# Causal mask by a product, exponential straight from PSUM, and another order of work in an attention stage

## The diff under test

- Copies of the identity and of the causal mask (spread over 8 heads) are made in bf16 by POOL in the experts stage.
- In lines and rope, TensorE puts the mask into the two scores' banks by a product of the two (`put_mask`, 392 columns for each bank); the scores' products are then accumulated onto it. DVE no longer adds the mask.
- In lines there is no maximum and no subtraction: ScalarE takes the exponential straight from PSUM, ahead of its copy of the queries and keys. In rope, DVE takes the maximum and subtracts it straight from PSUM.
- In lines, gathered rows are added and statistics taken at the start of a step, the norm's power on POOL comes before the line products, and DVE applies the norm ahead of the residual. The third gather is issued before the first step, the fourth after the first step's keys.
- In the experts stage, the first gathered rows are added before the last two of the shared expert's, whose banks are taken in another order, and the late weights are loaded after the third gather.
- DVE and POOL still make half of the keys' blocks each.

```diff
@@ -294,6 +294,9 @@
         meanvar = sb("meanvar", [P, LANES, 2])
         rstd = sb("rstd", [P, LANES, 2])
         half_power = sb("half_power", [P, 1])
+        ident16 = sb("ident16", [P, P], BF)
+        causal16 = sb("causal16", [P, HPC, TOK], BF)
+        masks = sem("masks")
         eps = sb("eps", [P, 1])
         one = sb("one", [P, 1])
         spare = sb("spare", [P, LANES])
@@ -456,13 +459,27 @@
                                     ALU.subtract).then_inc(s["shifted"], 1)
 
         def softmax_exp(act, s, probs, scale, i, lane):
-            act.wait_ge(s["shifted"], s.done(i, lane))
+            act.wait_ge(s["shifted"], s.done(i, lane) - TILES)
             nc.scalar.activation(probs, probs, ACT.Exp, scale=scale).then_inc(s["probs"], 1)
 
         def clear_probs(dve, probs):
 
             chain = Chain(dve, early)
             chain.link(nc.vector.memset(probs, 0.0))
+
+        def put_mask(pe, lane):
+
+            pe.wait_ge(masks, 2)
+            for g in range(2):
+                pe.matmul(bank(lane, 2 + g)[:, 0:HPC * TOK], ident16[:], causal16[:].rearrange("p h k -> p (h k)"),
+                          start=True, stop=False)
+
+        def scored(lane):
+
+            return banks(lane, 2, 2)[:, :, 0:HPC * TOK].rearrange("p g (h k) -> p g h k", h=HPC)
+
+        def by_group(ap):
+            return ap.rearrange("p (g h) k -> p g h k", g=2)
 
         def probs_turn(pe, s, probs, i, lane):
 
@@ -902,7 +919,7 @@
                 "sent", "xg_psum", "xgT", "up", "silu", "made", "madeT_psum", "madeT", "y_psum", "y")}
             xg_in = [sem(f"moe_xg_in{k}") for k in range(AHEAD)]
             y_out = [sem(f"moe_y_out{k}") for k in range(LANES)]
-            free = (1, 2, 3, 4, 5, 6, 7, 0)
+            free = (1, 0, 4, 2, 3, 5, 6, 7)
             got = [sem(f"moe_got{i}") for i in range(STEPS)]
 
             def opening(eng, front, before):
@@ -937,7 +954,7 @@
                         fetch(i + AHEAD - 1)
                     sp.wait_ge(e["y"], EARLY + i + 1)
                     sp.dma_start(y_slots[i * P:(i + 1) * P], y[:, i % LANES]).then_inc(y_out[i % LANES], 16)
-                for i in range(2):
+                for i in range(3):
                     sp.wait_ge(got[i], 16 * 2 * LANES)
                 for g in LATE:
                     load_group(sp, g)
@@ -1182,6 +1199,9 @@
                         nc.vector.tensor_copy(y[:, n % LANES], ps[:, 1, 0:D]).then_inc(e["y"], 1)
                 for t in range(EARLY, TILES):
                     add_common(t, SLOT_TILES)
+                    if t == TILES - 3:
+                        dve.wait_ge(e["y"], SLOT_TILES + t + 1)
+                        routed["add"](dve, chain, 0)
                 dve.wait_ge(e["y"], SLOT_TILES + TILES)
 
             def gpsimd(pool):
@@ -1193,6 +1213,8 @@
                 nc.gpsimd.memset(both[:, TILES], 0.0).then_inc(e["tables"], 1)
                 pads = hidden.rearrange("p f t (b s) -> p (f t b) s", b=PAIR)[:, :, TOK:SLOT]
                 nc.gpsimd.memset(pads, 0.0).then_inc(e["tables"], 1)
+                nc.gpsimd.tensor_copy(ident16[:], ident[:]).then_inc(masks, 1)
+                nc.gpsimd.tensor_copy(causal16[:], spread(causal[:], 1, HPC)).then_inc(masks, 1)
                 pool.wait_ge(e["slots"], 2)
                 pool.wait_ge(x_cleared, 16)
                 for t in range(TILES):
@@ -1244,7 +1266,7 @@
 
         def lines_stage():
             v, cut = small_buffers()
-            scores, probs, pT = v["scores"], v["probs"], v["pT"]
+            probs, pT = v["probs"], v["pT"]
             flat = cut.take([P, LANES, D])
             outer = cut.take([P, LANES, 2 * HEADS, 4, 4])
             lines = cut.take([P, LANES, 2 * HEADS, LINES])
@@ -1266,16 +1288,18 @@
 
                 def steps(nxt, cur):
                     for l in lanes(cur):
+                        if cur == 0:
+                            pe.wait_ge(room["room"], room.done(cur, l))
+                        put_mask(pe, l)
+                    for l in lanes(cur):
                         pe.wait_ge(t["kbd_lo"], t.done(cur, l))
                         pe.wait_ge(t["kbd_hi"], t.done(cur, l))
-                        if cur == 0:
-                            pe.wait_ge(room["room"], room.done(cur, l))
                         for g in range(2):
                             for b in range(PAIR):
                                 mm = pe.matmul(bank(l, 2 + g)[SLOT * b:SLOT * (b + 1), 0:HPC * TOK],
                                                v["qT"][0:LC, l, 0, SLOT * b:SLOT * (b + 1)],
                                                kbd(l)[:, b, g * HPC:(g + 1) * HPC].rearrange("p h k -> p (h k)"),
-                                               start=True, stop=True)
+                                               start=False, stop=True)
                         mm.then_inc(t["scores"], 1)
                     for l in lanes(cur):
                         pe.wait_ge(t["v"], t.done(cur, l))
@@ -1322,12 +1346,14 @@
                 def steps(nxt, cur):
                     for l in lanes(nxt):
                         norm_keep(act, s, nxt, l)
+                    for l in lanes(cur):
+                        act.wait_ge(t["scores"], t.done(cur, l))
+                        nc.scalar.activation(by_group(probs[:, l, :, 0:TOK]), scored(l), ACT.Exp,
+                                             scale=float(LINES) ** -0.5).then_inc(t["probs"], 1)
                     for l in lanes(nxt):
                         act.wait_ge(t["qk_psum"], t.done(nxt, l))
                         nc.scalar.copy(flat[:, l], bank(l, 1)[:, 0:D]).then_inc(e["qk"], 1)
                     yield
-                    for l in lanes(cur):
-                        softmax_exp(act, t, probs[:, l, :, 0:TOK], float(LINES) ** -0.5, cur, l)
                     for l in lanes(cur):
                         probs_keep(act, t, pT, cur, l)
                     yield
@@ -1357,26 +1383,20 @@
 
             def vector(dve, before):
                 need(dve, "lines")
-                clear_probs(dve, probs)
                 first, second = Chain(dve, early), Chain(dve, late_part)
 
                 def steps(nxt, cur):
                     if nxt is None:
                         all_read(dve, room, steps=STEPS - 1)
                     if nxt == 0:
-                        routed["add"](dve, first, 0)
                         norm_stats(dve, s, first, 0)
                         for l in lanes(nxt):
                             norm_apply(dve, s, nxt, l)
-                    yield
-                    for l in lanes(cur):
-                        dve.wait_ge(t["scores"], t.done(cur, l))
-                        sc = scores[:, l, :, 0:TOK]
-                        second.link(nc.vector.tensor_tensor(
-                            sc.rearrange("p (g h) k -> p g h k", g=2),
-                            banks(l, 2, 2)[:, :, 0:HPC * TOK].rearrange("p g (h k) -> p g h k", h=HPC),
-                            spread(spread(causal[:], 1, HPC), 1, 2), ALU.add))
-                        softmax_shift(dve, t, second, sc, probs[:, l, :, 0:TOK], cur, l)
+                        clear_probs(dve, probs)
+                    if nxt is not None and nxt + 1 < STEPS:
+                        routed["add"](dve, first, nxt + 1)
+                        norm_stats(dve, s, first, nxt + 1)
+                    yield
                     yield
                     for l in lanes(nxt):
                         dve.wait_ge(e["minors"], done(nxt, l))
@@ -1402,12 +1422,9 @@
                     for l in lanes(nxt):
                         block_keys(dve, t, nxt, l, 0, "kbd_lo")
                     yield
-                    if nxt is not None and nxt + 1 < STEPS:
-                        routed["add"](dve, first, nxt + 1)
-                        norm_stats(dve, s, first, nxt + 1)
+                    norm_finish(dve, s, nxt)
                     for l in lanes(cur):
                         residual(dve, t, room, second, bo1, cur, l, 1)
-                    norm_finish(dve, s, nxt)
                     if nxt is None:
                         all_read(dve, room)
 
@@ -1420,7 +1437,11 @@
                 routed["fetch"](pool, 1)
                 for l in range(LANES):
                     norm_power(pool, s, 0, l)
+                routed["fetch"](pool, 2)
                 for i in range(STEPS):
+                    if i + 1 < STEPS:
+                        for l in range(LANES):
+                            norm_power(pool, s, i + 1, l)
                     for l in range(LANES):
                         pool.wait_ge(e["qk"], done(i, l))
                         p = flat[:, l].rearrange("p (s h c) -> p s h c", s=2, c=4)
@@ -1439,11 +1460,8 @@
                         ins.then_inc(e["minors"], 1)
                     for l in range(LANES):
                         block_keys(pool, t, i, l, 1, "kbd_hi")
-                    if i < 2:
-                        routed["fetch"](pool, 2 + i)
```

(23 more changed lines are left out.)

## What the kernel has to compute

```python
# layer 1: scores of unit 6-vectors made from 2x2 minors
parts = [p1[..., i] * p2[..., j] - p1[..., j] * p2[..., i] for i, j in _PAIRS]
L / n                                     # n is the norm, clipped at 1e-12
scores = jnp.einsum('bqhc,bkhc->bhqk', L_q, JL_k) * 6.0 ** (-0.5)
scores = jnp.where(causal, scores, -jnp.inf)
attn = jax.nn.softmax(scores, axis=-1)
out = jnp.einsum('bhqk,bkhd->bqhd', attn, v).reshape(B, T, D)
return out @ W_out.T + b_out
# layer 3: rotary embedding of Q and K, then
logits = jnp.einsum('bhnd,bhmd->bhnm', Q, K) * scale
logits = jnp.where(causal, logits, -jnp.inf)
probs = jax.nn.softmax(logits, axis=-1)
# mixture of experts, layer 0
out = (shared + routed) / (N_SHARED + TOP_K)
```

## Baseline

| what | us |
|---|---|
| median of 3 runs | 738.46 (736.65 to 741.26) |
| profiled execution, its time | 736.78 |
| profiled execution, its span | 735.0 |
| PE (TensorE matmul) busy | 609.5 (83%) |
| DVE busy | 427.3 (58%) |
| ACT (ScalarE) busy | 225.4 (31%) |
| POOL busy | 168.8 (23%) |
| chain that ended last: PE / DVE / POOL / issue / ACT | 51% / 28% / 7% / 6% / 5% |

### Profiler output for the unedited kernel

The page is one execution under the profiler, slowest core; times in us unless marked ns, Lnnn a source line. Parts: engine busy times, 40 slices in busy tenths (PEclk is TensorE's granted clock), DMA queues, the critical chain, the costliest instruction groups (busy, mean ns, idle before and its releaser), DMA issues.

```text
span 735.0 us, 11236 instructions
## 1 busy us (share of the span) xinstructions
PE 609.5 (83%) x4335; PEld 444.8 (61%) x4335; DVE 427.3 (58%) x978; ACT 225.4 (31%) x492; POOL 168.8 (23%) x243
## 2 busy tenths in 40 slices
PE   7999788899999984768758898898679986989576
PEld 4688565456666663445547777687446773656465
DVE  0377644111212135779975566955667587888866
ACT  1143322122222203335532224432322252544232
POOL 3010125300000044655422042301112003222210
PEclk9999868999999995789989999998959898999789
DMA  9991041411111129410000000000000000000001
GB/s 292 307 418 55 1 172 66 136 29 44 43 44 44 44 71 296 135 30 0 2 0 1 1 3 2 2 2 2 1 0 1 0 1 0 1 1 2 0 12 33
DMA packets 29764, 42.15 MB, mean 57 GB/s; under 512 B 6913, under 2 KB 24209, under 8 KB 28562
## 3 DMA queue, kind: packets, MB, share of 16 engines
q1 hardware_dynamic: 28178, 37.26, 15.0%
q0 software_dynamic: 1536, 4.20, 1.8%
HBM read 33.30 MB, written 8.14 MB: 56 GB/s over the span
## 4 chain that ended last, share of the span: by engine, by line
PE 51%; DVE 28%; POOL 7%; issue 6%; ACT 5%; DMA 1%; SPq 0%; DVEq 0%; ACTq 0%; POOLq 0%
PE ps L1024 9%; PE ps L1045 5%; PE ps L1645 3%; PE ps L586 2%; DVE arena L1685 2%; PE ps L749 2%; PE ps L1818 2%; DVE smax L454 2%; POOL x_slots L1200 2%; PE ps L487 2%; DVE arena L455 2%; PE ps L2085 2%; PE ps L1837 2%; DVE stat L376 2%; PE ps L990 2%
## 5 line engine op out<-in xcount | busy, mean ns | idle before, releaser
L386 POOL TENSOR_TENSOR rstd<-meanvar,eps 128x1 f32<-128x1 f32 x64 | 12.2, 190 | 282.2 <-DVE meanvar L381 282.2
L1024 PE MATMUL ps<-experts,xT 128*128 x160 | 72.2, 594 | 2.4 <-ACT xT L1086 2.4
L1175 DVE TENSOR_TENSOR on<-on,ps 128x512 f32<-128x512 f32 x20 | 13.8, 688 | 76.3 <-ACT on L1092 76.3
L432 ACT COPY xT<-ps 128x256 f32<-128x256 f32 x48 | 16.1, 375 | 114.0 <-PE ps L427 114.0
L1024 PEld LDWEIGHTS ps<-experts,xT 128*128 128x128 f32 x160 | 30.2, 190 | 32.6 <-issue 31.7
L427 PE MATMUL ps<-w_ident,xn 128*128 128x128 f32 x112 | 21.9, 314 | 31.2 <-DVE xn L395 31.1
L1210 POOL DMA_INDIRECT experts<-y_slots,slot_out x16 | 15.5, 970 | 132.1 <-DMA y_slots<-y 127.8
L427 PEld LDWEIGHTS ps<-w_ident,xn 128*128 128x128 f32 x112 | 13.6, 154 | 43.1 <-issue 32.3
L1045 PE MATMUL ps<-experts,oT 128*128 x160 | 38.1, 381 | 1.0 <-DVE y L1182 1.0
L1092 ACT ACTIVATE on<-ps 128x512 f32<-128x512 f32 x20 | 11.9, 597 | 87.7 <-PE ps L1024 87.7
L472 PE MATMUL ps<-w_ident,arena 128*128 128x128 f32 x192 | 27.5, 297 | 11.8 <-ACT arena L460 11.8
(11 more groups left out here) (274 smaller groups left out, 1381.6 us busy)
## 6 DMA issues: line engine op xcount, KB each, us to landing
experts<-in_moe_up SPq DMA_DIRECT2D x8, 1024.0 KB, 14.5
experts<-in_moe_down SPq DMA_DIRECT2D x8, 512.0 KB, 15.6
x_slots<-padded SPq DMA_DIRECT2D x1, 2560.0 KB, 10.0
arena<-x_slots SPq DMA_DIRECT2D x20, 128.0 KB, 2.2
y_slots<-y SPq DMA_DIRECT2D x20, 128.0 KB, 1.7
experts<-in_q_w SPq DMA_DIRECT2D x2, 1024.0 KB, 6.1
arena<-in_patches SPq DMA_DIRECT2D x3, 512.0 KB, 6.4
arena<-in_patches SPq DMA_DIRECT2D x1, 1536.0 KB, 10.0
```

The costliest lines, as they stand in the source:

```text
L1024: mm = pe.matmul(ps[half_of(g), 4 + 2 * (i % 2) + side, 0:FF], xgT[:, i % 2, c, half_of(g)], by_expert[:, owners[i * SIDES + g], at:at + F ...
```

## Expected

The prediction took the step-to-step chain to bound lines, with POOL's path the limit after the change, near 21.5 us per step. Its terms, 10 + 4 + 0.5 - 1.5 = 13 us less, gave 725.5 us, range 719 to 732.

## Measured

New time over old: 0.964, so faster.

The kernel after takes 712.89 us (median of 4 runs, 711.70 to 713.92), beside 737.89 us (median of 4 runs, 736.65 to 741.26) of the kernel before. The ratio is 0.964 with a 95% interval of 0.9614 to 0.9667: 25 us less, where 13 us were forecast.

What follows compares the result with a forecast made beforehand.

Steps and rivals of the forecast that it cites:

- The lines term: Lines stage: gathers leave the step-to-step chain and DVE's softmax work goes; three steps 10 us less, the last about 4 us.
- The start of the stage: Start of lines: third gather and norm's power ahead of POOL's first line products cost perhaps 1 to 2 us.
- the rope term: Rope stage: only DVE's mask addition goes, on the chain in two steps of four; mask products offset most; 0 to 1 us gained.
- The strongest way to the other side: Lines' first products held back 6 us, exponentials lengthen steps 3 us, mask products cost a microsecond in eight steps: about 746 us.

## Looking back

### Why the prediction was wrong on the size, and where it was right

The forecast was 725.5 us (719 to 732), 13 us less than before: 10 and 4 us from the lines stage, 0.5 us from the rope stage, less 1.5 us for the start of lines. The kernel took 712.89 us.

**The main cause of the gain lies in the lines stage: the rows gathered for a pair of tiles are there a step ahead.** Before, each of its first two full steps went from the keys' blocks through four gathers on POOL, the norm's power and DVE's normalisation to the next projections, while TensorE stood idle for 2.6 us in the first and 5.0 us in the second. After, the gathers, the added rows, the statistics and the power lie beside the scores. Three steps went from 74.45 to 64.64 us. With the whole change and only the third and fourth gather put back behind the keys' blocks of their steps, these three steps took 74.27 us again and the kernel 725.07 us, where it took 713.54 us with both early (in a kernel on the same chip that lacks only the mask products of the rope stage). The rest of the gain is 4.2 us in the last lines step, from the softmax, and 8.2 us in the rope stage.

**The lines term was right.** The forecast was 10 us for three steps and 4 us for the last, and 9.81 and 4.19 us came, 14.0 in all. Its account was also right that DVE's softmax (mask added, maximum, subtraction, 2.9 us per lane) is a second limit that shows where no gather stands. The order of work alone took 7.55 us off the three steps and nothing off the last; the new softmax alone took nothing off the three and 5.5 us off the last. Together they gave 9.81 and 4.19. That the last step came out at 4 us holds some luck: in the kernel after, its sixteen transposes of the probabilities ran at a granted clock of 0.50 and took 3.47 us, and with the new softmax alone 1.91 us at 1.00. The split over the steps was less good: 4 us in each of the first two were forecast and 1 to 2 in the third, and 2.8, 5.3 and 1.7 us came. In the first, TensorE made the scores at the lower level of its clock (5.50 us instead of 2.79). Before, they were as slow (5.47 us), but the gathers hid it; with the gathers gone they are on the chain.

**The start of the stage was put 1.5 us too high, by two errors of opposite sign.** "The third gather at the start of the stage and the norm's power ahead of POOL's first line products" were to cost 1 to 2 us. The first keys were copied at 290.79 us instead of 290.64, so the net cost is 0.15 us. From the first power of the norm to POOL's first line product it took 8.9 us instead of 5.2, which is 3.8 us more, nearly twice the upper end of the forecast. The gather has little part in it: with the third gather put back to its old place it was still 8.8 us. What stands there is DVE's clearing of a buffer, the addition of the next rows and their statistics, which the next power waits for. The forecast left out that the first gathered rows are now added ahead of the last sums of the experts stage: the first power starts at 274.85 us instead of 278.43, and these 3.6 us pay for it.

**The step that failed is the rope term.** The forecast was that the addition goes "on the chain in two steps of four; the mask's products take most of it back: 0 to 1 us gained". The stage went from 98.11 to 89.91 us, and this 7.7 us of the total's miss is the largest part of it. Two things were wrong in the step: the mask's products take nothing back, and the sum has no term for TensorE's clock, which came with 5.1 of the 8.2 us (0.8, 2.5 and 1.7 below, rounded). The place of the addition on the chain was right; it gave 3.1 us.

- The three full steps gained 2.0 us (from 19.10, 19.28 and 18.37 to 18.26, 18.27 and 18.26). In the second, the additions had been on the chain, and POOL's blocks of keys are the next limit: 1.0 us. The mask's products cost nothing there: with the rope stage's mask products left out, the second and third step still took 18.27 us each.
- In the first full step they paid instead of costing: 0.8 us. With them, TensorE made the scores in 3.74 us at a granted clock of 1.00. In the kernel that differs only by leaving them out it took 4.55 us at 0.62, as in the four kernels with the old rope code (4.58 to 4.63 us), and the step was 19.07 us long.
- In the last step, which the forecast did count as one of its two, both lanes' additions lie one behind the other in front of everything that is left: the second exponential starts 3.79 us behind the beginning of DVE's softmax instead of 5.81. That is 2.0 us.
- From there to the last residual it took 8.80 us instead of 11.33, 2.5 us less. The same 92 products of TensorE, from the first transpose to the last residual, ran at a granted clock of 0.75 instead of 0.54: the 64 weighing products took 2.52 us instead of 3.63, the output products 1.90 instead of 3.10. The clock was at its lower level at the first transpose in both kernels; after, it rose 4.8 us later, and before 12.2 us later. TensorE had stood idle for 3.28 us ahead of them instead of 4.29, and between the two lanes' transposes it no longer stood idle for 0.93 us. The new rope code alone, in the old kernel, has this clock too (0.75, stage 91.65 us), and all four kernels with the old rope code have 0.54 or 0.55. Without the mask's products it stays high (0.79). So it follows the new softmax on DVE. That the shorter idle stretches are what brings the clock back sooner is the likeliest reading, but it is not shown: the idle time was not varied by itself.

These are 6.5 us of the code. The other 1.7 us are the first projection, at the full level of TensorE's clock (3.71 us) instead of partly at the lower one (5.40 us). That went with the kernel around the stage: with rope's code as before and lines changed, the stage took 96.36 us, again with the higher clock there. All five kernels with the new order of work in lines have it, and the three without have the lower one; how that order reaches a stage 200 us later is open.

**The rest is not of the changed code.** Quant, conv and memory took 0.8 us less in the profiled pair, and 214.0 to 219.3 us over eight kernels with the same code there. Lines 14.0, start -0.15, rope 8.2 and this 0.8 (with 0.06 in mix) are the 22.9 us between the two profiled executions. The medians differ by 25.0 us; of the missing 2.1 us, 1.1 are the profiled run of before below its median and 1.0 that of after above its own. The kernel before itself gave medians of 736.90 to 740.97 us in three sets of runs, at mean granted clocks of 0.902 to 0.911.

The strongest way to the other side was a time of 746 us, by POOL's first line products held back by 6 us, exponentials ahead of ScalarE's copy that lengthen every step by 3 us, and mask products that cost a microsecond in each step. The first line products started at 283.78 us instead of 283.60. The table load and the exponentials do stand on the chain now, with 2.84 us in each full step of lines, and the mask's products with 0.66 us in two of them, but less than the gathers, the power and DVE's softmax had taken: every step got shorter. They are not free. With the new order and the old softmax the third step took 19.51 us, and with both 20.74.

### What to carry to other kernels

Where a loop has work that is only needed in the next step (gathered rows, statistics, a norm's power), look at whether it stands between this step's last product and the next step's first. Move it a whole step ahead, with the transfers that it waits for: here, with the rows' addition, the statistics and the power early but the gathers late, three steps took 74.27 us (74.45 before the change), and with the gathers early as well 64.64 us. Cost a saving in a last, unoverlapped step at its full length. Then compare TensorE's granted clock over the same instructions of both traces: a shorter piece of work on another engine came with 2.5 us of clock here, and cheap products put ahead of a burst with 0.8 us.

### What the runs showed of the hardware

**DVE operations are stretched beside POOL's work, and the stretch moves with the order of work.** The groups by shape of before and then of after (busy us, mean ns of one | idle):

```profile
L395 DVE TENSOR_SCALAR xn<-h,meanvar,rstd 128x256 f32<-128x256 f32 x56 | 24.7, 472 | 13.8 <-POOL rstd L389 13.6
...
L1220 DVE SCALAR_TENSOR_TENSOR h<-experts,share,h 128x256 f32<-128x256 f32 x16 | 14.6, 951 | 0.2
```

```profile
L398 DVE TENSOR_SCALAR xn<-h,meanvar,rstd 128x256 f32<-128x256 f32 x56 | 30.7, 581 | 8.2 <-POOL rstd L392 7.9
...
L1242 DVE SCALAR_TENSOR_TENSOR h<-experts,share,h 128x256 f32<-128x256 f32 x16 | 7.1, 482 | 0.8 <-DMA experts<-y_slots,slot_out 0.6
```

Adding a gathered row takes 951 ns on average before and 482 ns after. The mean of before hides two sizes: six of the sixteen additions began while POOL made blocks of keys and took 1.73 us each, and the other ten took 0.48 us. After, all sixteen stand behind the blocks. The normalisation (L395, now L398) took their place beside them and went from 472 to 581 ns on average; in the first full step two of them took 3.26 us. So DVE's row additions shrank by 7.5 us without being changed, and its normalisations grew by 6.0 us. The Trainium skill, "SBUF — State Buffer", section "Who interferes with whom", says that a DVE instruction with two inputs in SBUF contends with a GpSimd instruction that reads SBUF, and that this contention is an exclusive lock. By that rule, the traces agree for the row additions (both inputs in SBUF): each of the six slow ones began after a block product of POOL and ended 0.28 us behind its end, at 294.55 and 296.21 us in the first full step, where POOL's products ended at 294.27 and 295.93 us.

**The lower level of TensorE's clock turned up in the same places of the same code.** The last stretch of the old rope code had a granted clock of 0.55 (0.54 from the first transpose on) in four kernels whose rope stages began between 590 and 605 us. The scores of rope's first full step took 4.55 to 4.63 us at 0.62 or 0.63 in five kernels and 3.74 us at 1.00 in the three that put 0.2-us mask products ahead of them. The first projection had either 0.78 or 1.00, depending on the kernel around it, worth 1.7 us, and one kernel's runs spread by 8 us (719.31 to 727.65) with mean clocks from 0.902 to 0.920. A microsecond in a total can't be argued from such a pair; the stage's own windows have to be read.
